# Float16 halves of x1 made in the attention, and a depthwise convolution in 16-channel chunks with 9 matmuls per channel and strip

**Profiler page.** The page is one execution under the profiler, slowest core; times in us unless marked ns, Lnnn a source line. Parts: engine busy times, 40 slices in busy tenths (PEclk is TensorE's granted clock), DMA queues, the critical chain, the costliest instruction groups (busy, mean ns, idle before and its releaser), DMA issues. The chain is left out here.

```text
span 3747.4 us, 98846 instructions
## 1 busy us (share of the span) xinstructions
PE 2958.4 (79%) x28695; PEld 2540.6 (68%) x28695; DVE 2568.4 (69%) x8195; ACT 2211.7 (59%) x5951; POOL 1845.7 (49%) x1899
## 2 busy tenths in 40 slices
PE   0176667999999999999999999307999898935565
PEld 0166666777777777777777777206999898934555
DVE  6899996888888888888888888485555454511222
ACT  0133333888888888888888888303555455522222
POOL 0377774445555555444444445226667565303444
PEclk9999999999999999999999999758999899968899
DMA  7444442333333333333333333328475848366654
GB/s 286 149 148 144 143 138 85 72 78 78 78 78 77 78 78 78 78 78 78 78 78 78 78 78 78 102 55 149 126 186 128 157 132 165 89 228 248 249 190 187
DMA packets 660340, 457.26 MB, mean 122 GB/s; under 512 B 312231, under 2 KB 591034, under 8 KB 652843
## 3 DMA queue, kind: packets, MB, share of 16 engines
q1 hardware_dynamic: 644062, 354.44, 37.2%
q10 hardware_dynamic: 16128, 100.67, 7.0%
HBM read 271.28 MB, written 170.15 MB: 118 GB/s over the span
## 5 line engine op out<-in xcount | busy, mean ns | idle before, releaser
L826 ACT ACTIVATE at_p<-at_p,at_top 128x256 f32<-128x256 f32 x2048 | 1016.3, 500 | 13.6 <-DVE at_top L740 3.1
L1173 PE MATMUL cv_cp<-cv_tk,cv_xc 128*128 128x96 f16 (+1 forms) x4608 | 691.4, 259 | 98.6 <-DMA cv_xl<-cv_xc 70.7
L740 DVE CUSTOM_DVE_ANT_0 at_p<-at_s,nbias 128x256 f32<-128x256 f32 x2048 | 759.7, 418 | 1.6 <-PE at_s L648 1.2
L1173 PE MATMUL cv_cp<-cv_tk,cv_xl 128*128 128x36 f16 (+1 forms) x4608 | 622.5, 220 | 9.7 <-issue 9.7
L1173 PEld LDWEIGHTS cv_cp<-cv_tk,cv_xc 128*128 128x128 f16 x4608 | 549.3, 157 | 105.2 <-issue 104.1
L662 PE MATMUL at_ptp<-ident,at_p 128*128 128x128 f32 x4096 | 587.2, 276 | 2.3 <-ACT at_p L826 2.3
L866 POOL TENSOR_TENSOR at_rb<-at_rec,half 128x256 f32<-128x256 f32 x256 | 158.0, 617 | 861.9 <-DVE at_rec L755 861.9
L1173 PEld LDWEIGHTS cv_cp<-cv_tk,cv_xl 128*128 128x128 f16 x4608 | 564.8, 154 | 9.3 <-issue 6.3
L662 PEld LDWEIGHTS at_ptp<-ident,at_p 128*128 128x128 f32 x4096 | 458.7, 141 | 88.5 <-issue 84.2
L834 ACT ACTIVATE at_pt<-at_ptp 128x512 f32<-128x512 f32 x512 | 305.8, 597 | 187.6 <-PE at_ptp L662 152.4
L1149 POOL TENSOR_TENSOR cv_raw<-cv_raw,mean 128x1024 f32<-128x1024 f32 x80 | 240.6, 3007 | 345.6 <-DMA cv_raw<-x_halo 345.6
(11 more groups left out here) (148 smaller groups left out, 6197.1 us busy)
## 6 DMA issues: line engine op xcount, KB each, us to landing
cv_raw<-x_halo SPq DMA_DIRECT2D x80, 512.0 KB, 7.1
st_x<-in_x_dram SPq DMA_DIRECT2D x8, 4096.0 KB, 12.1
no_x<-in_x_dram SPq DMA_DIRECT2D x512, 64.0 KB
zn_transposed<-no_z ACTq DMA_DIRECT2D x64, 512.0 KB, 3.2
at_znt<-zn_transposed SPq DMA_DIRECT2D x256, 128.0 KB, 2.2
at_x<-in_x_dram SPq DMA_DIRECT2D x512, 64.0 KB
x_rows<-at_x SPq DMA_DIRECT2D x512, 64.0 KB
x_halo<-at_x SPq DMA_DIRECT2D x512, 64.0 KB
```

Of the source, the lines that this page charges most:

```text
L740: last = dve.tensor_tensor_reduce(out=probs[u % 2][:, h, j, :], in0=s_ps[h][:, j, :], in1=b["nbias"][:, j, h, :], scale=1.0, scalar=3.0e38 ...
L826: last = act.activation(row, row, ACT.Exp, scale=-1.0, bias=top[u % 2][:, j, h:h + 1], accum_out=tot[u % 2][:, j, h:h + 1])
L1173: last = nc.tensor.matmul(to, blocks, taps, start=last is None, stop=(high == 1 and arow == 2 and side == 1))
```

**Starting point.**

| quantity | value |
|---|---|
| time, median of 3 runs | 3743.26 us (3741.26 to 3749.74) |
| the profiled execution's own time / its span | 3749.25 us / 3747.4 us |
| busy: PE / PE loads / DVE / ACT / POOL | 79% / 68% / 69% / 59% / 49% |
| mean granted TensorE clock | 0.948 |
| DMA over the span | 457.26 MB, mean 122 GB/s |
| DMA packets | 660,340, of them 312,231 under 512 B |
| first load of cv_raw issued (the convolution's start) | 2498.75 us |

**Reference program.**

```python
# _gn: group norm over rows, columns and the 4 channels of each of 32 groups, eps 1e-5
x = x + attention(_gn(x))        # layer 0: layer norm over channels; q, k, v, gate and bias projections;
                                 # softmax attention along each of the 256 rows, 4 heads of 32; gate; Wout
x = x + gated_conv(_gn(x))       # layer 1

def gated_conv(x):               # all convolutions are depthwise, 7 x 7, circular, written with FFTs in the original
    gate_A, gate_B = sigmoid(conv(gA, x)), sigmoid(conv(gB, x))
    a = spatial(A_kernel) * gate_A          # is zero but for 7 x 7 pixels at the image's corners
    b = conv(B_kernel, x) * gate_B
    # 8 steps of the same scan h = sigmoid(-a) * h + sigmoid(a) * (softplus(b) + 1e-6), in log space
    return h_final @ W_out + b_out
```

**Patch.**

- The attention multiplies x1 by a power of two, s0, found in the statistics stage (W_out of the attention, its bias terms and the mean carry s0, and the last add divides by it). GpSimd, which subtracts the mean from x1 there anyway, now also rounds the difference to float16 (high) and subtracts that (low). x_halo holds the two halves, 16 channels of each in one piece of 64 bytes, and is stored from them.
- The corner stage folds the group norm's scale into the taps, writes them to flat_kernels with gate and B taps and their high and low halves interleaved, and writes the taps for neighbouring columns (side_kernels) and constant rows for the shift of the mean (shift_rows).
- The convolution has 8 chunks of 16 channels in place of 4 of 32, so 32 steps of 16 channels by 8 x 16 blocks. Nothing is computed on the loaded data: xm (own rows, 128 partitions), xu (3 rows above and 3 below, 96) and xs (columns of neighbouring blocks, 84, with 2 rows of a constant) come straight from x_halo in pieces of 1,024 bytes a block row, in two buffers. The taps of a chunk lie in two buffers too: tk, tu and ts are loaded for the next chunk during the first step of a chunk.
- Each channel and strip has 9 matmuls: 256 columns from xs with the shift; three times 256 from xm and 192 from xu; twice 96 from xs, in all 1,792.
- ScalarE and VectorE treat 16 channels at a time in cv_soft; the exponential and logarithm of a step come in the middle of the next step's gates.

```diff
 BH, BW = 8, 16
 assert BH * BW == P
 HB, WB = N // BH, N // BW
-PITCH = BW + 2 * R
+PITCH = 20
 WROWS = BH + 2 * R
-TAPROWS = TAPS * 2 * PITCH
-FLAT = TAPROWS + BW
-XSCALE = 16.0
+FIRST = BW - 1 - R
+STEP = 2 * 2
+FLAT = WROWS * PITCH * STEP
+FRONT = (BH - 1) * PITCH * STEP
+TAIL = FRONT + BW * STEP
+SIDE_ROWS = 2 * TAPS + BH - 1
+SIDE_COLS = 2 * BW + 2 * 2 * R
+SIDE_FLAT = SIDE_ROWS * SIDE_COLS
+SIDE_PX = 2 * R * WROWS
+SHIFT_ROWS = 2
 KTOP = 256.0
+HALF_TOP = 32768.0
 EXPONENT = 0x7F800000
-CCH = 32
+CCH = 16
 NCC = C // CCH
 SROWS = 8
 STRIPS = HB // SROWS
...
+def twice(t, step):
+    return bass.AP(t.tensor, t.offset, [list(t.ap[0]), [step, 2]] + [list(x) for x in t.ap[1:]])
...
+        halves = [sb(f"at_halves{s}", [P, WT, NCC, 2, CCH], F16) for s in range(3)]
...
-                    sp.dma_start(row_of(halo[t], r + BH), x1[s][:, t, :].rearrange("p (q c) -> p q c", c=CCH))\
-                        .then_inc(stored[s], 16)
+            def store_halves(r, u):
+                s = u % 3
+                for t in range(WT):
+                    sp.dma_start(row_of(halo[t], r + BH), halves[s][:, t, :, :, :].rearrange("p q a c -> p q (a c)"))\
+                        .then_inc(halves_out[s], 16)
...
             def step(i, u, t):
+                if u >= 3:
+                    hold(sp, low_ready, i - 2, sp_passed)
+                    store_halves(i - 3, u - 3)
                 if before(i, N - AHEAD - 2):
                     hold(sp, gv_done, i + (AHEAD + 1), sp_passed)
                     load(i + (AHEAD + 2), u + AHEAD + 2)
...
-                dve.tensor_tensor(x1[s][:, :, :].rearrange("p t c -> p (t c)"), or_ps[:, 0, :],
-                                  xin[s][:, :, :].rearrange("p t c -> p (t c)"), ALU.add).then_inc(x1_ready, 1)
+                dve.scalar_tensor_tensor(x1[s][:, :, :].rearrange("p t c -> p (t c)"),
+                                         xin[s][:, :, :].rearrange("p t c -> p (t c)"), b["s0"][:, 0:1], or_ps[:, 0, :],
+                                         ALU.mult, ALU.add).then_inc(x1_ready, 1)
...
+                parts = dev[:, :, :].rearrange("p t (q c) -> p t q c", c=CCH)
+                if u >= 3:
+                    hold(pool, halves_out[u % 3], turns_before(r, u, t, 3) * (STORES * 16), pool_passed)
+                hold(pool, acc_done, r + 1, pool_passed)
+                pool.tensor_copy(halves[u % 3][:, :, :, 0, :], parts).then_inc(high_ready, 1)
+                hold(pool, high_ready, r + 1, pool_passed)
+                pool.tensor_tensor(halves[u % 3][:, :, :, 1, :], parts, halves[u % 3][:, :, :, 0, :], ALU.subtract)\
+                    .then_inc(low_ready, 1)
...
+            sp.dma_start(d["x1h"][:, 0:BH], d["x1h"][:, N:N + BH]).then_inc(halo_done, 16)
+            sp.dma_start(d["x1h"][:, N + BH:HPAD], d["x1h"][:, BH:2 * BH]).then_inc(halo_done, 16)
...
+                sp.dma_start(d["flat"][:, at0:at0 + n], zero[:, 0:n]).then_inc(taps_out, 16)
+            sp.wait_ge(flat_ready, 2)
+            sp.dma_start(d["flat"][0, FRONT:FRONT + C * FLAT].rearrange("(c x) -> c x", x=FLAT),
+                         flat[:, :, :, :, :].rearrange("p r u k a -> p (r u k a)")).then_inc(taps_out, 16)
+            sp.wait_ge(rows_ready, 2)
+            sp.dma_start(d["shift"], offs[:, :, :, :].rearrange("p a r x -> p a (r x)")).then_inc(taps_out, 16)
+            sp.wait_ge(side_ready, 4 * R)
+            sp.dma_start(d["side"], side[:, :, :, :].rearrange("p s r x -> p s (r x)")).then_inc(taps_out, 16)
+            sp.wait_ge(taps_out, 16 * 5)
...
+            dve.wait_ge(column_done, 1)
+            ch.step(dve.tensor_scalar(column[:, 0:1], cps[:, 0:1], peak[:, 3:4], None, ALU.mult))
+            ch.step(dve.tensor_scalar(taps[:, :, :], b["ktaps"][:, :, :], column[:, 0:1], None, ALU.mult))
+            dve.wait_ge(zeroed, 1)
+            high, low = (flat[:, 0:TAPS, FIRST:FIRST + TAPS, :, a] for a in range(2))
+            tapped = taps[:, :, :].rearrange("p k (t u) -> p t u k", u=TAPS)
+            dve.tensor_copy(high, tapped).then_inc(flat_ready, 1)
+            dve.wait_ge(flat_ready, 1)
...
+            dve.wait_ge(flat_ready, 2)
+            dve.wait_ge(zeroed, 4)
+            for far in range(2):
+                for m in range(R):
+                    n = R - m if far else m + 1
+                    j = FIRST + (m + R + 1 if far else 0)
+                    col = 0 if far else BW - 1 - m
+                    rows = side[:, far * R + m, TAPS:2 * TAPS, :].rearrange("p t (u k) -> p t u k", k=2)
+                    dve.tensor_copy(rows[:, :, col:col + n, :], flat[:, 0:TAPS, j:j + n, :, 0]).then_inc(side_ready, 1)
+                    col = BW + (R if far else R - 1 - m)
+                    dve.tensor_copy(rows[:, :, col:col + n, :], flat[:, 0:TAPS, j:j + n, :, 1]).then_inc(side_ready, 1)
...
     EG = 4
-    SUB = 16
-    SUBS = CCH // SUB
...
+    HIGH, LOW = 0, 1
+    WIDE = WB * 2 * CCH
+    ROW = BW * WIDE
+    ENDS = 2 * R * BW
...
-        raw = [sb(f"cv_raw{j}", [P, XP, WB, CCH]) for j in range(PIECES)]
-        xc = [sb(f"cv_xc{s}", [P, 2, XR, WB, CCH], F16) for s in range(2)]
-        xl = [sb(f"cv_xl{s}", [P, 2, XR, WB, CCH], F16) for s in range(2)]
-        tk = [sb(f"cv_tk{g}", [P, TG, 2, WROWS, 2, PITCH], F16) for g in range(TGS)]
-        h = [sb(f"cv_h{s}", [P, SUB, P]) for s in range(2)]
-        soft = sb("cv_soft", [P, SUB, P])
-        cp = [ctx.enter_context(nc.psum_tensor(f"cv_cp{s}", [P, EG, BH, 2, BW], F32)) for s in range(EGS)]
...
+        xm, xu, xs = ([sb(f"cv_{n}{k}", [P, SROWS, WB, 2, CCH], F16) for k in range(2)] for n in ("xm", "xu", "xs"))
+        tk = [sb(f"cv_tk{k}", [P, CCH, WROWS, PITCH, 2, 2], F16) for k in range(2)]
+        tu = [sb(f"cv_tu{k}", [P, CCH, 2 * R, PITCH, 2, 2], F16) for k in range(2)]
+        ts = [sb(f"cv_ts{k}", [P, CCH, BH, SIDE_COLS], F16) for k in range(2)]
+        h = [sb(f"cv_h{k}", [P, CCH, P]) for k in range(2)]
+        soft = sb("cv_soft", [P, CCH, P])
+        cp = [ctx.enter_context(nc.psum_tensor(f"cv_cp{g}", [P, EG, BH, BW, 2], F32)) for g in range(GPS)]
...
+            def load(q, s, k):
+                v = d["x1h"][ds(q, 1)].squeeze(0)
+                first = s * SROWS * BH
+                def blocks(row, n):
+                    of = v[row:row + n]
+                    return bass.AP(of.tensor, of.offset, [[WIDE, n * BW], [BH * ROW, SROWS], [1, WIDE]])
+                for to, p0, row, n in ((xm, 0, first + BH, BH), (xu, 0, first + BH - R, R), (xu, R * BW, first + 2 * BH, R)):
+                    sp.dma_start(to[k][p0:p0 + n * BW, :, :, :, :].rearrange("p a b e c -> p a (b e c)"), blocks(row, n))\
+                        .then_inc(x_in[k], 16)
+                for far in range(2):
+                    for m in range(R):
+                        col = m if far else BW - R + m
+                        p0 = far * R + m
+                        rows = v[first + BH - R:first + BH - R + WROWS, col]
+                        for to, of, n in ((0, 1, WB - 1), (WB - 1, 0, 1)) if far else ((1, 0, WB - 1), (0, WB - 1, 1)):
+                            src = bass.AP(rows.tensor, rows[:, of].offset, [[ROW, WROWS], [BH * ROW, SROWS], [1, n * 2 * CCH]])
+                            sp.dma_start(xs[k][p0:SIDE_PX:2 * R, :, to:to + n, :, :].rearrange("p a b e c -> p a (b e c)"), src)\
+                                .then_inc(x_in[k], 16)
+            def kernels(q, k):
+                at0 = q * (CCH * FLAT)
+                taps = bass.AP(d["flat"].tensor, at0, [[PITCH * STEP, BH], [STEP, BW], [1, CCH * FLAT]])
+                sp.dma_start(tk[k][:, :, :, :, :, :].rearrange("p c r u k a -> p (c r u k a)"), taps).then_inc(t_in[k], 16)
+                for p0, r0, line in ((0, R, -2), (R * BW, 0, R + 1)):
+                    for i in range(R):
+                        taps = bass.AP(d["flat"].tensor, at0 + (FRONT + (line + i) * PITCH * STEP),
+                                       [[STEP, BW], [FLAT, CCH], [1, R * PITCH * STEP]])
+                        sp.dma_start(tu[k][p0 + i * BW:p0 + (i + 1) * BW, :, r0:r0 + R].rearrange("p c r u k a -> p c (r u k a)"),
+                                     taps).then_inc(t_in[k], 16)
+                for s in range(2 * R):
+                    taps = bass.AP(d["side"].tensor, q * (CCH * 2 * R * SIDE_FLAT) + s * SIDE_FLAT,
+                                   [[SIDE_COLS, WROWS], [2 * R * SIDE_FLAT, CCH], [1, BH * SIDE_COLS]])
+                    sp.dma_start(ts[k][s:SIDE_PX:2 * R, :, :, :].rearrange("p c r x -> p c (r x)"), taps)\
+                        .then_inc(t_in[k], 16)
+                of = d["shift"][ds(q * CCH, CCH)].rearrange("c a x -> a c x")
+                sp.dma_start(ts[k][SIDE_PX:SIDE_PX + SHIFT_ROWS, :, :, :].rearrange("p c r x -> p c (r x)"), of)\
+                    .then_inc(t_in[k], 16)
+            def chunks(j, last):
+                for c in range(2):
+                    for s in range(STRIPS):
+                        more = s < STRIPS - 1
```

(131 more changed lines are left out.)

319 lines of the change are left out of this document (132 added, 187 removed).

**Forecast.** In the convolution, DMA at 80 us a chunk was to bound, just above TensorE's 73: eight chunks 640 us plus first loads 35, a gain of about 125, less some 5 (corner stage) and 5 (attention), gives 3625 us, range 3530 to 3720.

**Outcome.** The edit cost 5.3% of the run time.

The changed kernel takes 3944.51 us (median of 4 runs, 3940.15 to 3947.28) where the kernel before takes 3746.36 us on the same chip: the ratio is 1.0529, 95% interval 1.0511 to 1.0547. That is 198 us slower, where 120 us faster was forecast.

The account below looks back on a forecast made before the run.

Parts of the forecast that it names:

- a gain of 125 us in the convolution: Convolution stage: eight chunks at 640 us and first loads at 35, against some 800 us for the stage before.
- a chunk takes 80 us: Convolution loads: 20.5 MB per chunk at 250 to 260 GB/s take 80 us, where TensorE needs 73.
- A column costs 0.47 ns and a matmul 32 ns more, so a channel takes 1.13 us.: Convolution matmuls: 9 matmuls, 1,792 columns take 1.13 us per channel and strip, 580 us for 512; TensorE gives back about 160.
- The first loads at 35.: Start of the convolution: the first loads were put at 35 us, beside 640 us for the eight chunks.
- 5 us in the corner stage and 5 in the attention.: Costs against the gain: some 5 us for corner-stage taps, 5 in the PE-bound attention, where extra GpSimd operations and 64-byte pieces fit.
- The strongest way to a slower kernel: Convolution loads: 1 KB pieces and overlapping tap reads stay at 157 GB/s, 164 MB take 1045 us, kernel near 4000; slower 0.10.

**Why the prediction was wrong.**

It forecast 3625 us (3530 to 3720) and a gain of 125 us in the convolution; 3944.5 us was measured. The failed step is the price of the loads, "a chunk takes 80 us": it took 118 us, because the load of the taps ran at 100 GB/s and not at 250 to 260.

**The main cause.** Once per 16-channel chunk the changed kernel loads 128 partitions x 35,840 bytes of taps (4.59 MB) with a DMA whose source is 8 x 16 overlapping rows. It takes 46 us, 100 GB/s. The x data for the step after next stand behind it, so TensorE stops for 51 to 54 us, seven times. With six of the eight tap loads left out the kernel took 3681.63 us. With the loads kept whole, but their source written as one dimension of 128 rows (wrong tap values, same bytes), it took 3690.91 us; the same rows with a gap of 512 bytes after every 16 took 3932.86 us. So the shape of this one load costs about 240 us, more than the whole slowdown of 198.

**Why that shape is slow.** The four shapes that were run fit one reading: what counts is where in SBUF the engines write at the same time. "Ports" is the count of SBUF write ports that the engines reach at once. The last column is measured from a load's first packet to its last.

| tap load | engines | ports by the page's formula | median ns of a 35,840-byte packet | engines x rate | whole load |
|---|---|---|---|---|---|
| 8 x 16 rows, one DMA (the change) | 8 | 4 | 2609 | 110 GB/s | 99 to 101 GB/s |
| 8 DMAs, 16 neighbouring partitions each | 16 | 4 | 5008 | 115 GB/s | 105 to 114 GB/s |
| 8 DMAs, every 8th partition | 16 | 8 | 2774 | 207 GB/s | 190 to 198 GB/s |
| one dimension of 128 rows | 16 | 16 | 1326 | 432 GB/s | 305 to 353 GB/s |

"Engines x rate" is the packet's bytes over its median time, times the engines; it is 26 to 29 GB/s for each port in every row. The whole load comes to less, 19 to 29 GB/s a port, the least with 16 ports. The column of ports rests on the Trainium skill, page "SBUF — State Buffer", section "Door 1: The DMA port swizzle": 16 ports, the port chosen by partition bits 2 to 4 and 6, so that four neighbours and the four that lie 32 further share one. The packets' rates agree with that count in all four shapes. For the engines, the Trainium skill's page "DMA: Bandwidth & Descriptors", section "Why a DMA increments its semaphore by 16 and not by 1", says that the number at work is the largest up to 16 that divides the outermost dimension of both sides, which is 8 here; the DMA share of 0.58 in the change's window and 1.01 with 16 partitions per DMA agree, and so do the packets under way during the stage's first load: 8.0 and 15.8 on average. That in the 8 x 16 shape each engine takes one group of 16 partitions in order is inferred; the profile used here doesn't record which engine wrote which partition. So it is shown that the shape sets the rate, and the ports are the explanation that fits.

**Step by step.**

- "A column costs 0.47 ns and a matmul 32 ns more, so a channel takes 1.13 us." The direction was right and the size too small: it takes 0.88 us at full clock. The forecast split the time into a price per column and a constant of 32 ns per matmul. 1,792 columns x 0.47 ns are 0.84 us, so on that split hardly any of the constant is left; and the split itself doesn't hold: behind a matmul of 256 columns the next one starts a median of 155 ns later in the kernel before and 123 ns after the change. Why was not looked into. 512 channels and strips are 450 us at full clock (490 us measured, part of it at half clock), not 580. The larger gain was hidden by waits.
- "At 250 to 260 GB/s a chunk takes 80 us." This is the step that failed. It divided the sum of bytes by a rate taken from other DMAs: 258 GB/s at the output stage's start, and a load of 4 MB with one dimension of 128 rows in 12.1 us. A chunk took some 118 us and the stage moved 172 GB/s at a DMA share of 0.74. With the taps' source in one dimension a chunk took 87 us, the stage moved 225 GB/s and the kernel's 3690.9 us lay inside the forecast's range, so this one load is some 240 us of the miss of 320. The profile before had a load much like the new one, the convolution's old taps, which wrote 16 neighbouring partitions per DMA too (count, KB each, median us from issue to landing):

```profile
cv_tk<-flat_kernels SPq DMA_DIRECT2D x128, 154.0 KB, 9.1
```

  Eight such DMAs are issued together. An estimate from this row is 8 x 154 KB / 9.1 us, about 139 GB/s, or 33 us for 4.59 MB; and that trace's packets of 616 bytes took a median of 86 ns, 7.2 GB/s an engine, the very rate that was measured when the new load was cut into DMAs of 16 neighbouring partitions. Small packets alone don't explain it, since those of 512 bytes took 27 ns, 19 GB/s. So the warning was in the trace.
- The order of the queue was not thought of, and turned out not to matter by itself: the forecast took loads as bytes that are spread over the chunk, though all taps are issued in its first step. But with the tap loads on a queue of their own the kernel took 3949.5 us, as slow as with one queue: both queues feed the same engines, and in 45 us of such a stretch the taps' packets took 56% of the engines' time and the x loads' 9%.
- "The first loads at 35." 73 us, since the first matmul waits for a tap load too; with the one-dimensional source TensorE's wait there is 41.8 us in place of 78.6.
- "5 us in the corner stage and 5 in the attention." 13.6 and 4.9 (the latter is all that came before the corner stage). Of the 13.6 us, 9.3 are a longer way to the corner patch, which VectorE waits for: two x_halo copies are now issued ahead of the corner's rows, and SyncE then waits 7.3 us for these rows before it issues the patch loads, where it waited under 0.1 us before. The other 4.3 us lie at the end, mostly in VectorE's memset of cv_xs (3.47 us), which the convolution's first load now waits for. Both causes are inferred from the order in the traces; no run changed either. The attention was judged well: its window of 1790 us has TensorE busy 1702 us against 1699 before, although GpSimd rose from 858 to 1125 us there. The end, from the last matmul on, grew by 14.5 us, 12 of them before the output stage's first transpose (43 us before, 55 after); nothing had been set aside for it.
- The strongest way to a slower kernel was said to be that the 1 KB pieces and the overlapping tap reads move no faster than 157 GB/s, which gives near 4000 us. In the numbers that is almost what happened: 172 GB/s and 3944.5 us. It had a chance of 0.10 and should have had much more, since the rate had been measured for no DMA of the new shapes. The reason is another one, though. The 1,024-byte pieces of x were not the slow part: their packets took a median of 46 ns, 22 GB/s an engine. Nor was it the overlap: with rows that don't overlap the kernel took 3932.9 us. And TensorE didn't wait for each step but for one step per chunk. The slow part was the tap load, with packets 35 times as large, by its 8 x 16 shape.

**What is left.** With the one-dimensional tap load TensorE still waits 162 us for x loads. One step per chunk has 21 us of tap issues and 15 us of x issues on SyncE's queue against 14 us of matmuls. That is shown by that run's timeline and wasn't tried further. Nor was a fast load with the right taps: the one-dimensional source holds wrong numbers, and whether one can be had at less cost than it saves is open.

**What to carry to other kernels.**

Price a new DMA by a row of a DMA with the same shape: how many partitions it writes at once, whether they are neighbours, and how many dimensions the DRAM side has; not by the best rate of the kernel. A large load to all 128 partitions wants a source that is one dimension of 128 rows; with a source of 8 x 16 rows it took 46 us here in place of 13 to 15. When TensorE's work shrinks by a third, ask first which load must arrive within the new, shorter step, and what is issued ahead of it.

**What the runs showed of the hardware.**

- A DMA issue can block for long behind a slow load: 37.4 us for one of 120 KB, where the median is 0.42 us. Putting the load on another queue moved the block to the other queue's loads (67.65 us for twelve issues that otherwise take 11 to 14).
- Twice the engines gave next to nothing for a load of 8 groups of 16 neighbouring partitions: packets of 2609 ns with 8 engines and 5008 ns with 16, a load in 46 and in 40 to 44 us.
- VectorE seems to be held by a GpSimd memset. In the corner stage after the change two small operations that take about 0.2 us took 4.4 and 4.5 us and ended within 0.1 us of the memset that began just before. That is one case, and no run moved the memset. It cost nothing here, since VectorE waits 36.88 us for the corner patch afterwards:

```profile
2390.26 4.71 POOL L1017 MEMSET co_side<- 128x5544 f16 x1
2390.29 0.19 DVE L1028 TENSOR_TENSOR co_rs<-co_tot,co_rs 128x32 f32<-128x32 f32 x1
2390.52 4.49 DVE L1029 TENSOR_SCALAR co_rs<-co_rs,s 128x32 f32<-128x32 f32 x1
2390.67 4.41 DVE L1031 TENSOR_SCALAR co_mdev<-co_tot 128x128 f32<-128x128 f32 x1
...
2437.72 6.68 DVE L1081 TENSOR_TENSOR co_patch<-co_patch,mean0s 49x6272 f32<-49x6272 f32 x1 [36.88 <-DMA co_patch<-corner_square]
```
- After a wait of 52 us TensorE started at a granted clock of 0.50 (1.2 GHz): a matmul of 256 columns took 410 to 430 ns for the first three channels and 290 ns after them, when the clock was back at 1.00 (2.4 GHz). Three channels of 1.5 us in place of 0.88 are some 2 us a stall, 13 us for seven by this estimate, little beside the stalls themselves.
